# GRU recurrence: z's sigmoid and n's tanh as one ScalarE sigmoid over two PSUM banks

### What is the reference?

```python
def _L1_cond_ref(initial_state, inputs, W_ih, W_hh, b_ih, b_hh):
    def cell(h, x):
        gi = x @ W_ih + b_ih
        gh = h @ W_hh + b_hh
        i_r, i_z, i_n = jnp.split(gi, 3, axis=-1)
        h_r, h_z, h_n = jnp.split(gh, 3, axis=-1)
        r = jax.nn.sigmoid(i_r + h_r)
        z = jax.nn.sigmoid(i_z + h_z)
        n = jnp.tanh(i_n + r * h_n)
        h_new = (1.0 - z) * n + z * h
        return (h_new, h_new)
    xs = jnp.swapaxes(inputs, 0, 1)
    _, hs = jax.lax.scan(cell, initial_state, xs)
    return jnp.swapaxes(hs, 0, 1)
```

### What was edited?

In each step ScalarE runs one sigmoid over 16 elements, z's 8 and n's 8, read from two PSUM banks, instead of a sigmoid over z's 8 and a tanh over n's 8. It waits for z's products and for n's scan. The scale of the activation is doubled, because tanh(x) = 2 sigmoid(2x) - 1; for this, z's weights, bias and input share are scaled by -0.5 in the setup, and the twos and ones of n are folded into the terms that the h scan combines (`zrow`, `hrow`). The negation of h becomes a subtraction from a constant, with two operands. z's input share goes to SBUF with n's, and both are copied into PSUM step by step, 48 elements instead of 24, into halves that alternate between even and odd steps. The diff, cut to its core:

```diff
-        gs = sb("gs", [P, 3], F32)
+        gs = sb("gs", [P, 4], F32)
+        negsc = sb("negsc", [P, GC], F32)
...
-        gin = sb("gin", [P, 2, STEPS, GC, 3], F32)
+        gin = sb("gin", [P, 2, STEPS, 2, GC, 3], F32)
...
-        pk = [psum(f"pk{n}", 512) for n in range(4)]
+        pk_all = psum("pk", 2048)
+        pk = [pk_all[:, 512 * n:512 * n + 512] for n in range(4)]
...
-        ps_r, ps_z, ps_n, ps_row = pk
+        ps_r, ps_row, ps_n, ps_z = pk
         gi_bank = [psA_bank[1], psA_bank[0]]
         GI_ORDER = [4, 5, 0, 1, 2, 3]
         GI_FIRST = 18
         GI_ACT = {21: 0, 23: 1, 28: 4, 30: 5}
         GI_DVE = {48: 2, 52: 3}
+        pk_banks = pk_all[:, :].rearrange("p (n c) -> p n c", n=4)
+        odd = [slice(3 * GC * a, 3 * GC * a + 3 * GC) for a in range(2)]
+        n_and_z = [pk_banks[:, 1::2, odd[a]][:, :, 2::3] for a in range(2)]
+        nz_share = [pk_banks[:, 2:4, odd[a]] for a in range(2)]
         hrow = ps_row[:, 384:432].rearrange("p (a g e) -> p a g e", a=2, e=3)
-        npre = ps_row[:, 432:456].rearrange("p (g e) -> p g e", e=3)
+        npre = [ps_row[:, odd[a]] for a in range(2)]
...
-                pool.wait_ge(biasS_ok, 2)
-                nc.gpsimd.memset(gin[:, par, :, :, 1], 0.0).then_inc(ginit, 1)
+                pool.wait_ge(biasS_ok, 3)
+                nc.gpsimd.memset(gin[:, par, :, 0, :, 1], 0.0).then_inc(ginit, 1)
+                nc.gpsimd.memset(gin[:, par, :, 1, :, 0:2], 0.0).then_inc(ginit, 1)
                 for c in range(KC):
-                    nc.gpsimd.tensor_copy(gin[:, par, :, B * c:B * c + B, 0],
+                    nc.gpsimd.tensor_copy(gin[:, par, :, 0, B * c:B * c + B, 0],
                                           biasS[:, 6 + c:7 + c].unsqueeze(2).broadcast_to([P, STEPS, B])).then_inc(ginit, 1)
...
-                    if gate == 1:
-                        if nblk == 0:
-                            act.wait_ge(acc_ok, 2)
-                        half = ps_z[:, STEPS * GC * npar:STEPS * GC * (npar + 1)]
-                        dst = half.rearrange("p (u c b) -> p c b u", c=KC, b=B)[:, c]
-                    else:
-                        dst = gin[:, npar, :, B * c:B * c + B, 2].rearrange("p u b -> p b u")
+                        act.wait_ge(biasS_ok, 3)
+                    dst = gin[:, npar, :, int(gate == 1), B * c:B * c + B, 2].rearrange("p u b -> p b u")
                     nc.scalar.activation(dst, gi_bank[j % 2][:, P * (j // 2):P * (j // 2 + 1)].rearrange("p (b u) -> p b u", b=B),
-                                         ACT.Identity, bias=biasS[:, m:m + 1], scale=gs[:, 0:1]).then_inc(gi_ok, 1)
+                                         ACT.Identity, bias=biasS[:, m:m + 1], scale=gs[:, 3:4] if gate == 1 else gs[:, 0:1]).then_inc(gi_ok, 1)
...
                 act.wait_ge(r_ps, t + 1)
                 nc.scalar.activation(rrow[:, :, 2], ps_r[:, gate_cols(par, u)], ACT.Sigmoid, scale=inv_s).then_inc(r_ok, 1)
                 act.wait_ge(z_ps, t + 1)
-                nc.scalar.activation(zrow[:, :, 2], ps_z[:, gate_cols(par, u)], ACT.Sigmoid, scale=neg_s).then_inc(z_ok, 1)
                 act.wait_ge(npre_ok, t + 1)
-                nc.scalar.activation(hrow[:, u % 2, :, 0], npre[:, :, 2], ACT.Tanh, scale=inv_s).then_inc(tanh_ok, 1)
+                nc.scalar.activation(zrow[:, :, 1:3].rearrange("p g e -> p e g"), n_and_z[u % 2], ACT.Sigmoid,
+                                     scale=two_s).then_inc(nz_ok, 1)
 
             def n_share(par, u):
-                nc.scalar.copy(ps_n[:, 0:3 * GC], gin[:, par, u].rearrange("p g e -> p (g e)")).then_inc(ncopy_ok, 1)
+                nc.scalar.copy(nz_share[u % 2], gin[:, par, u].rearrange("p a g e -> p a (g e)")).then_inc(ncopy_ok, 1)
...
-                        act.wait_ge(gi_ok, blk * 4 + 6)
+                        act.wait_ge(gi_ok, blk * 4 + 8)
                         if not ffn1:
-                            act.wait_ge(ginit, 6)
+                            act.wait_ge(ginit, 8)
                         n_share(1 - par, 0)
...
-            n_out4 = ps_n[:, 0:3 * GC].rearrange("p (c b s) -> p c b s", c=KC, s=3)
-
-            def accumulate(gate):
+
+            n_out4, z_out4 = ([t[:, odd[a]].rearrange("p (c b s) -> p c b s", c=KC, s=3) for a in range(2)] for t in (ps_n, ps_z))
+
+            def accumulate_r():
                 for half in range(2):
-                    mm = nc.tensor.matmul((ps_r, ps_z)[gate][:, H * half:H * half + H], selT[:, 0, NBLK, :], onesb[:, :],
+                    mm = nc.tensor.matmul(ps_r[:, H * half:H * half + H], selT[:, 0, NBLK, :], onesb[:, :],
                                           start=not half, stop=False, skip_group_check=True)
                 mm.then_inc(acc_ok, 1)
 
-            def accumulate_n():
-                nc.tensor.matmul(ps_n[:, 0:3 * GC], selT[:, 0, NBLK, :], onesb[:, 0:3 * GC],
+            def accumulate_share(bank):
+                nc.tensor.matmul(bank[:, 0:6 * GC], selT[:, 0, NBLK, :], onesb[:, 0:6 * GC],
                                  start=True, stop=False, skip_group_check=True).then_inc(acc_ok, 1)
 
-            def product(gate, w, part, hp, at, last=None):
+            def product(gate, w, part, hp, at, odd_t, last=None):
 
                 for c in range(KC):
                     for k in range(KC):
                         lhsT = w[:, k, gate * H + c * P:gate * H + (c + 1) * P]
                         if part == "both":
                             rhs = hp[:, :, k * B:(k + 1) * B, 2].rearrange("p a b -> p b a")
-                            o = n_out4[:, c, :, 0:2]
+                            o = n_out4[odd_t][:, c, :, 0:2]
                         else:
                             rhs = hp[:, part, k * B:(k + 1) * B, 2]
-                            o = n_out4[:, c, :, 0] if gate == 2 else (ps_r, ps_z)[gate][:, at + c * B:at + (c + 1) * B]
+                            o = (ps_r[:, at + c * B:at + (c + 1) * B], z_out4[odd_t][:, c, :, 2], n_out4[odd_t][:, c, :, 0])[gate]
                         mm = nc.tensor.matmul(o, lhsT, rhs, start=False, stop=(last is not None and k == KC - 1),
                                               skip_group_check=True)
                 if last is not None:
                     mm.then_inc(last, 1)
 
             def pe_step(t, par, u, nblk):
-                hp = hpart[:, u % 2]
+                hp, odd_t = hpart[:, u % 2], u % 2
                 at = gate_cols(par, u).start
                 pe.wait_ge(hhi_ok, t + 1)
                 if nblk is not None and 2 * u - 2 in GI_DVE:
                     pe.wait_ge(gid_ok, nblk * 2 + (GI_DVE[2 * u - 2] - 1))
-                product(0, wlo, 0, hp, at)
-                product(0, whi, 0, hp, at)
+                product(0, wlo, 0, hp, at, odd_t)
+                product(0, whi, 0, hp, at, odd_t)
                 pe.wait_ge(ncopy_ok, t + 1)
-                product(2, wlo, 0, hp, at)
+                product(2, wlo, 0, hp, at, odd_t)
                 pe.wait_ge(hlo_ok, t + 1)
-                product(0, whi, 1, hp, at, r_ps)
-                product(2, whi, "both", hp, at, n_ps)
-                if nblk is not None and u - 1 in GI_ACT and GI_ACT[u - 1] > 3:
-                    pe.wait_ge(gi_ok, nblk * 4 + (GI_ACT[u - 1] - 1))
-                product(1, wlo, 0, hp, at)
-                product(1, whi, 0, hp, at)
-                product(1, whi, 1, hp, at, z_ps)
+                product(0, whi, 1, hp, at, odd_t, r_ps)
+                product(2, whi, "both", hp, at, odd_t, n_ps)
+                product(1, wlo, 0, hp, at, odd_t)
+                product(1, whi, 0, hp, at, odd_t)
+                product(1, whi, 1, hp, at, odd_t, z_ps)
...
-            v.tensor_scalar(flat(whs[:, :, :]), flat(whh[:, :, :]), gsc[:, 0:1], None, ALU.mult).then_inc(whs_ok, 1)
+            three, three_s = (t[:, :, :].rearrange("p c (g m) -> p c g m", g=3) for t in (whh, whs))
+            v.tensor_scalar(three_s[:, :, 0::2], three[:, :, 0::2], gsc[:, 0:1], None, ALU.mult).then_inc(whs_ok, 1)
+            v.tensor_scalar(three_s[:, :, 1], three[:, :, 1], gsc[:, 0:1], -0.5, ALU.mult, ALU.mult).then_inc(whs_ok, 1)
             v.tensor_tensor(gs[:, 0:1], gsc[:, 0:1], gsc[:, 1:2], ALU.mult).then_inc(gs_ok, 1)
             v.tensor_tensor(gs[:, 1:2], gexp[:, 0:1], gexp[:, 1:2], ALU.mult).then_inc(gsi_ok, 1)
-            v.tensor_scalar(gs[:, 2:3], gexp[:, 0:1], gexp[:, 1:2], -1.0, ALU.mult, ALU.mult).then_inc(gsi_ok, 1)
+            v.tensor_scalar(gs[:, 2:3], gexp[:, 0:1], gexp[:, 1:2], 2.0, ALU.mult, ALU.mult).then_inc(gsi_ok, 1)
+            v.tensor_scalar(gs[:, 3:4], gsc[:, 0:1], gsc[:, 1:2], -0.5, ALU.mult, ALU.mult).then_inc(gs_ok, 1)
...
-            v.tensor_copy(zrow[:, :, 1], gsc[:, 1:2].broadcast_to([P, GC])).then_inc(grow_ok, 1)
+            v.tensor_scalar(negsc[:, :], gsc[:, 1:2].broadcast_to([P, GC]), -1.0, None, ALU.mult).then_inc(grow_ok, 1)
...
```

(57 more changed lines are left out.)

### What does the profiler show before the change?

How to read it: one execution, slowest core, us unless ns; L and a number is a source line. 1 busy time by engine, 2 the same in 40 slices (tenths; PEclk the granted TensorE clock), 3 DMA queues, 4 the chain that set the end, 5 groups by cost and what they waited for, 6 DMA issues and landing times.

```text
span 594.3 us, 24296 instructions
## 1 busy us (share of the span) xinstructions
PE 462.2 (78%) x9741; PEld 369.4 (62%) x9741; DVE 451.0 (76%) x2306; ACT 309.0 (52%) x1573; POOL 94.8 (16%) x232
## 2 busy tenths in 40 slices
PE   2001675643879999999999999999999999978762
PEld 2001454431668977886886787688678778866641
DVE  4999999997788768668857865975786697567543
ACT  4178875636346555644554564464455446434423
POOL 3140000004011003201500410240041014002002
PEclk9999996557655555555555555555555555555555
DMA  9305000000000000000000000000000000000000
GB/s 306 154 10 187 18 2 1 2 2 0 1 4 3 4 3 3 3 6 9 4 4 12 4 3 13 3 4 4 11 4 3 13 3 4 3 13 3 4 10 9
DMA packets 8329, 12.58 MB, mean 21 GB/s; under 512 B 764, under 2 KB 6936, under 8 KB 8216
## 3 DMA queue, kind: packets, MB, share of 16 engines
q1 hardware_dynamic: 8072, 10.50, 5.1%
q10 hardware_dynamic: 144, 0.52, 0.4%
HBM read 9.98 MB, written 1.05 MB: 19 GB/s over the span
## 4 chain that ended last, share of the span: by engine, by line
PE 59%; DVE 28%; ACT 5%; issue 5%; DMA 1%; POOL 1%; SPq 0%; ACTq 0%; DVEq 0%; POOLq 0%
PE pk L911 38%; PE psA L814 8%; PE psA L756 7%; DVE hit L1069 6%; DVE hpart L1329 3%; DVE sg L1083 2%; PE psB L793 2%; PE psB L871 1%; ACT rrow L621 1%; DVE low L1076 1%; ACT zrow L623 1%; DVE pk L1324 1%; PE psB L782 1%; DVE mxa L1024 1%; PE psB L864 1%
## 5 line engine op out<-in xcount | busy, mean ns | idle before, releaser
L911 PE MATMUL pk<-hpart,whi 128*128 128x4 f16 (+1 forms) x5120 | 226.9, 167 | 0.0
L911 PE MATMUL pk<-hpart,wlo 128*128 128x4 f16 x3072 | 187.0, 168 | 23.8 <-DVE hpart L1329 18.5
L911 PEld LDWEIGHTS pk<-hpart,wlo 128*128 128x128 f16 x3072 | 142.7, 105 | 91.9 <-DVE hpart L1329 88.9
L911 PEld LDWEIGHTS pk<-hpart,whi 128*128 128x128 f16 x5120 | 195.8, 103 | 0.0
L621 ACT ACTIVATE rrow<-pk 128x8 f32<-128x8 f32 x256 | 46.3, 181 | 138.4 <-PE pk L911 136.6
L1324 DVE TENSOR_TENSOR_SCAN pk<-rrow,pk 128x24 f32<-128x24 f32 x256 | 54.3, 212 | 70.6 <-ACT rrow L621 58.8
L623 ACT ACTIVATE zrow<-pk 128x8 f32<-128x8 f32 x256 | 46.4, 181 | 62.9 <-PE pk L911 62.9
L1329 DVE TENSOR_TENSOR_SCAN hpart<-zrow,pk 128x24 f16<-128x24 f32 x256 | 52.2, 204 | 31.4 <-ACT pk L625 30.7
L686 PE MATMUL psA<-onesb,hit 128*128 128x1 bf16 x512 | 33.8, 170 | 49.7 <-DVE hit L1069 46.3
L814 PE MATMUL psA<-x1buf,wih 128*128 128x128 f32 x192 | 65.2, 452 | 0.8 <-DVE pk L1230 0.8
L686 PEld LDWEIGHTS psA<-onesb,hit 128*128 128x128 bf16 x512 | 23.5, 107 | 55.9 <-issue 43.6
(11 more groups left out here) (225 smaller groups left out, 761.8 us busy)
## 6 DMA issues: line engine op xcount, KB each, us to landing
w_g<-in_L_ffn_w_gate_dram SPq DMA_DIRECT2D x2, 1024.0 KB, 5.9
w_u<-in_L_ffn_w_up_dram SPq DMA_DIRECT2D x2, 1024.0 KB, 7.1
w_d<-in_L_ffn_w_down_dram SPq DMA_DIRECT2D x2, 1024.0 KB, 7.6
xs<-in_x_dram SPq DMA_DIRECT2D x4, 256.0 KB, 6.1
out_dram<-res SPq DMA_DIRECT2D x32, 32.0 KB, 1.6
whh<-in_L_cond_W_hh_dram SPq DMA_DIRECT2D x1, 768.0 KB, 9.7
wih<-in_L_cond_W_ih_dram SPq DMA_DIRECT2D x1, 768.0 KB, 10.9
cond_bc<-in_cond_dram ACTq DMA_DIRECT2D x1, 512.0 KB, 5.2
```

The lines of the kernel that those rows point to most:

```text
L911: mm = nc.tensor.matmul(o, lhsT, rhs, start=False, stop=(last is not None and k == KC - 1), skip_group_check=True)
```

### What were the times without the change?

| what | us |
|---|---|
| median of 3 runs | 597.57 |
| lowest, highest | 595.88, 597.77 |
| the profiled execution's own time | 596.01 |
| its span | 594.3 |
| PE busy (matmul) | 462.2 |
| PEld busy (weight load) | 369.4 |
| DVE busy | 451.0 |
| ACT busy | 309.0 |
| POOL busy | 94.8 |

### Did it help?

Slower: a run takes 2.0% more time than it did.

| what | before | after |
|---|---|---|
| median, us | 597.49 | 609.53 |
| lowest, highest, us | 595.88, 597.77 | 607.67, 610.0 |
| span of the profiled execution, us | 594.3 | 606.0 |

The change made the kernel slower: the ratio of the times is 1.0201, with a 95% interval of 1.0173 to 1.0229. That is 12 us, and the two ranges of times lie 10 us apart.

A forecast was written before the change was run, and what follows sets the result against it. The recurrence's ring, about 1.6 us 256 times, was taken as the bound. 112 steps x 0.028 us gave 3.1 us, less about 0.8 us of deductions and 0.3 us of setup: 2 us less, 595.5 us, range 591.5 to 599.5.

The forecast's parts named there:

- The joint sigmoid can start 0.04 us after the end of n's scan: ScalarE, each step: one joint activation can start near 396.77, 0.04 us sooner than tanh at 396.81.
- It lasts 0.012 us longer than tanh: ScalarE: 16 elements should take about 0.187 us, 0.012 more than tanh, leaving a gain of 0.028 us per step.
- It counts only in the 112 steps where VectorE is idle before the h scan: Recurrence: gain only where the scan waits for tanh, 112 of 256 steps, 30.7 us idle; worth 3.1 us.
- The doubled copy is off the path: Copy into PSUM in each step: adds perhaps 0.015 us, off the path, since ScalarE drops one activation beside it.
- the two-operand negation costs a little: Negation of h: costs a little more with two operands, part of about 0.8 us taken off the gain.
- The setup grows by 0.3 us: Setup ahead of the recurrence: a few small VectorE operations more, about 0.3 us.
- The counter-case of the forecast: Joint activation: two banks add 0.05 us or z's work follows late scans; 0.02 us net per step, 602.7 us; slower 0.15.
- ring: One recurrence step: TensorE's products, r's sigmoid, n's scan, tanh, h scan, then the next products; about 1.6 us, 256 times.

### Why was the prediction wrong?

The forecast was 595.5 us, 2 us faster, with 591.5 to 599.5 as its range. The kernel took 609.5 us, 12 us slower than the 597.5 before.

**The main cause.** The one joint sigmoid that replaces z's sigmoid and n's tanh made a step of the recurrence 0.040 us longer, 1.636 instead of 1.596 us. Over the 256 steps that is 10.3 of the 11.7 us by which the span grew. With the joint sigmoid split in two again and all the rest of the change kept, the step was back at 1.596 us and the kernel at 598.1 us, against 596.8 for the kernel before on the same chip. The joint sigmoid does this in two ways:

- *It starts 0.024 us later than tanh did*, 0.31 instead of 0.29 us after the start of n's scan. It has two things to wait for, z's products and n's scan, and in the compiled program the activation holds only one of the waits. That program put the wait for n's scan, written second and fulfilled last, into an instruction of its own ahead of the activation. Exchanging the two waits in the source, with nothing else changed, moved the start to 0.28 us, the step to 1.605 us and the time from 609.5 to 601.6 us. The reverse test agrees: a second wait ahead of tanh in the kernel before moved tanh to 0.31 us and the time from 596.8 to 600.5 us.
- *It takes 0.018 us more until the h scan can start.* It lasts 0.193 us where tanh lasted 0.175. Three parts make it up: tanh that starts 0.10 us or more behind the activation ahead of it, instead of 0.075, takes 0.162 us (0.013 less), a sigmoid of the same 8 elements takes 0.182 us when its output goes to SBUF and 0.162 when it goes to PSUM, where tanh's went (0.020 more), and 8 further elements add 0.011 us. That is 0.018 us in sum. Reading both inputs from one bank left 0.192 us, so the second bank is no part of it.

The Trainium skill, "Perfetto Trace Analysis", section "Identifying Dependency Chains", says that an instruction that waits for several engines may get EventSemaphore instructions ahead of it. The compiled program and the trace agree, with one such instruction of 17 ns in each of the 256 steps. From the scan's end to the sigmoid it is 0.10 us here, against 0.04 us with the wait on the activation.

The Trainium skill, "ScalarE: Activation LUTs", section "Step-by-step: what each stage is for", calls PSUM the faster target for ScalarE. The runs agree, with 0.162 against 0.182 us.

**Step by step.**

1. *The joint sigmoid can start 0.04 us after the end of n's scan, since tanh is held only by the issue of z's sigmoid ahead of it.* This step failed, and it turned the sign. The 0.04 us is right for a wait that sits on the activation itself. Where n's scan came late before the change, tanh followed it like this:

```profile
359.86 0.21 DVE L1324 TENSOR_TENSOR_SCAN pk<-rrow,pk 128x24 f32<-128x24 f32 x1 [0.77 <-ACT rrow L621]
360.11 0.16 ACT L625 ACTIVATE pk<-pk 128x8 f32<-128x8 f32 x1 [0.17 <-DVE pk L1324]
```

   The scan ends at 360.07, tanh starts at 360.11. But the joint sigmoid's wait was not on it, and it started 0.10 us after the scan's end, 0.024 us later than tanh had and not 0.04 us sooner. Even with the waits the right way round it could start only at 0.28 us after the scan's start: z's last matmul ends 0.04 us ahead of the scan, and the separate wait for it holds the sigmoid for 0.11 us. The separate wait costs about the issue slot that the dropped activation had freed, so with the waits exchanged 0.01 us was to be had where 0.04 was counted.

2. *It lasts 0.012 us longer than tanh.* It lasted 0.018 us longer. The price of 8 more elements was sized right (0.011), but it was added to tanh's 0.175, the time of an activation that starts 0.075 us behind another one and writes to PSUM. The base for a lone activation into SBUF was r's sigmoid, with 0.181 us on the page of the kernel before.

3. *It counts only in the 112 steps where VectorE is idle before the h scan.* Wrong, and it made the loss more than twice as large as it would have been. In the kernel before, the h scan started 0.20 or 0.21 us after tanh in 250 of 256 steps, with or without a VectorE filler in between. In 133 of the 158 steps with a filler between the two scans, the filler ended 0.04 to 0.09 us after tanh, when the h scan had just started. So it hid the wait and did not replace it. The steps with a filler and those without one both took 1.595 to 1.596 us before and 1.636 us after. The idle time said how long VectorE had nothing to do, not how often the scan was held.

4. *The doubled copy is off the path, the two-operand negation costs a little.* The first holds: with the sigmoid split in two and the doubled copy kept the step was 1.596 us, although the copy grew from 0.189 to 0.223 us where 0.015 us more was counted. The negation cost nothing, 0.162 against 0.165 us.

5. *The setup grows by 0.3 us.* The first h scan came 1.1 us later in the profiled execution and 1.3 us later with the sigmoid split in two. Some of it shows in a VectorE group of the setup that grew by 0.42 us while GpSimd ran its fills of the input shares, one of which is new. First the kernel before, then the kernel after:

```profile
145.10 3.01 DVE L1128 TENSOR_SCALAR eq<-bigS,thr 128x256 bf16<-128x256 f32 x4
```

```profile
145.60 3.43 DVE L1128 TENSOR_SCALAR eq<-bigS,thr 128x256 bf16<-128x256 f32 x4
...
148.35 0.53 POOL L387 MEMSET gin<- 128x512 f32 x1
```

   That the fill causes it is argued from the overlap and was not tried. The start of the recurrence also moved among traces with the same setup code, from 159.3 to 160.3 in three with the setup of before and from 160.4 to 161.8 in four with that of after. So single traces do not fix the size of this term.

The counter-case of the forecast was 0.02 us net on all 256 steps and 602.7 us, because the two PSUM banks lengthen the activation by 0.05 us or because waiting for both inputs puts z's work behind every late scan. It named the right instruction, with half the size. But the second bank cost nothing (0.193 against 0.192 us), and the cost of the two waits is there in every step, not only where a scan is late.

### What carries over to other kernels?

Two short activations merged into one saved an issue slot of 0.075 us here, and the second wait that the merged one needs cost as much or more. Where a merged instruction needs a second wait, look in the compiled program at which wait sits on the instruction, and write the waits so that the one fulfilled last does (7 to 8 us of 609 here). In the changed kernel, in the one with its waits exchanged and in the one with a second wait ahead of tanh, the wait written first was the one that sat on the activation. In a ring of small instructions, price a merged instruction by one that runs alone and writes to the same memory, not by one that overlaps its neighbour. And count how often a link of a ring holds it by the distance between the two starts over all steps: idle time hides it wherever filler work fits the gap.

### What did the hardware show that was not expected?

- With its wait as an instruction of its own, an activation started 0.10 to 0.11 us after the end of what it waited for, and 0.04 us after it with the wait on the activation. It costs this even when the other wait has long been fulfilled: in the few steps where n's scan ended over 0.15 us after z's last matmul, tanh started 0.24 to 0.25 us after the scan's start before the change, and the joint sigmoid 0.31 and 0.32 us in two of the three such steps after it. With its two waits exchanged it started at 0.25 us in two of three.
- An activation of 8 elements takes 0.162 us into PSUM when it starts 0.10 us or more behind another one, and 0.182 us into SBUF when it runs alone, but 0.175 and 0.176 us when it starts 0.075 us behind another one. 8 more elements cost 0.011 us, a second PSUM bank nothing.
- The Trainium skill, "ScalarE: Activation LUTs", section "What ACT_TABLE_LOAD costs", gives 0.833 ns per element; an estimate from it is 0.007 us for 8. The 0.011 us measured here is somewhat more, and it is the measured figure that counts for this kernel.
- The recorded granted clock of TensorE in the recurrence was 0.50 in the traces of before and after, the lower of its two levels (1.2 GHz), and 1.00, the upper one (2.4 GHz), throughout in the run whose sigmoid was cut to n's 8 elements. The mean duration of the small matmuls was 0.168 to 0.169 us in that run as well as after, so the record of the clock explains none of the differences here.
